# The weighted sums of a half's two groups one behind the other, with the fill between them moved behind

### Which function is being tuned?

```python
query = split_heads(q @ w_q.T + b_q)          # q: layernorm(x), 16 x 64 x 512
key = split_heads(k @ w_k.T + b_k)            # k = v = ctx, 16 x 1601 x 512
value = split_heads(v @ w_v.T + b_v)
scores = jnp.einsum('bhqd,bhkd->bhqk', query, key) / np.sqrt(D_K)
scores = jnp.where(mask == 0, jnp.float32(-1000000000.0), scores)
attn = jax.nn.softmax(scores, axis=-1)
x = jnp.einsum('bhqk,bhkd->bhqd', attn, value)
x = x.transpose(0, 2, 1, 3).reshape(B, S, D_MODEL)
return x @ w_o.T + b_o
```

### What does the change do?

In `pe_phase`, the fill that stood between the two weighted sums of a half (fill 12 in half 0, fill 10 in half 1) now stands behind the second. In VectorE's half 1, the outputs are taken ahead of emptying fill 10 instead of behind it. Half 0's order on VectorE and the order on ScalarE stay. The last batch's second half has no fills and stays as it was, so 31 halves change.

```diff
                 fill(10)
                 fill(11)
             weigh(0)
-            fill(12 - 2 * s)
             weigh(1)
-            for n in range(13 - 2 * s, NF[s]):
+            for n in range(12 - 2 * s, NF[s]):
                 fill(n)
...
                 empty(8)
                 lay("dve", dve, b, s, 3)
+                take_outputs_of()
                 empty(10)
-                take_outputs_of()
                 empty(11)
                 empty(13)
```

### Where does the old version spend its time?

The page is one execution under the profiler, slowest core; times in us unless marked ns, Lnnn a source line. Parts: engine busy times, 40 slices in busy tenths (PEclk is TensorE's granted clock), DMA queues, the critical chain, the costliest instruction groups (busy, mean ns, idle before and its releaser), DMA issues.

```text
span 1898.3 us, 46212 instructions
## 1 busy us (share of the span) xinstructions
PE 1845.3 (97%) x20639; PEld 1347.9 (71%) x20648; DVE 1019.9 (54%) x2429; ACT 742.7 (39%) x1133; POOL 53.5 (3%) x44
## 2 busy tenths in 40 slices
PE   7999999999999999999999999999999999989988
PEld 6777777777777777777777777777777775555444
DVE  6454545454545454545454545555555545556865
ACT  4243434343434343434343434343434332324454
POOL 0000000000000000000000000000000002241000
PEclk9999999999999999999999999999999999989999
DMA  5010101010202020201010101010101004424000
GB/s 197 23 49 23 49 24 49 9 64 2 71 2 71 1 71 2 70 2 60 12 56 16 57 16 56 16 51 21 46 27 45 27 1 151 156 90 135 1 17 28
DMA packets 58373, 88.54 MB, mean 47 GB/s; under 512 B 19264, under 2 KB 35648, under 8 KB 56896
## 3 DMA queue, kind: packets, MB, share of 16 engines
q1 hardware_dynamic: 58176, 85.59, 13.9%
HBM read 81.39 MB, written 4.19 MB: 45 GB/s over the span
## 4 chain that ended last, share of the span: by engine, by line
PE 92%; DVE 3%; ACT 2%; issue 2%; DMA 1%; SPq 0%; ACTq 0%; DVEq 0%
PE PS L348 23%; PE PS L349 20%; PE PS L350 20%; PE PS L419 6%; PE PS L402 6%; PE PS L438 5%; PE PS L851 5%; PE PS L882 3%; PE PS L924 1%; DMA raw<-in_w_gate 1%; PE PS L943 1%; PE PS L974 0%; PE PS L955 0%; DMA c_raw<-in_ctx 0%; ACT tern_gate L1048 0%
## 5 line engine op out<-in xcount | busy, mean ns | idle before, releaser
L348 PE MATMUL PS<-c_hi,wk_hi 128*128 128x512 f32 (+2 forms) x1024 | 374.8, 366 | 9.0 <-DVE c_lo L1527 9.0
L349 PE MATMUL PS<-c_lo,wk_hi 128*128 128x512 f32 (+2 forms) x1024 | 354.8, 347 | 0.5 <-issue 0.5
L350 PE MATMUL PS<-c_hi,wk_lo 128*128 128x512 f32 (+2 forms) x1024 | 351.5, 343 | 0.0
L348 PE MATMUL PS<-wv_hi,c_hi 128*128 128x512 f32 (+1 forms) x832 | 339.8, 408 | 0.6 <-DVE kT L501 0.6
L349 PE MATMUL PS<-wv_lo,c_hi 128*128 128x512 f32 (+1 forms) x832 | 330.1, 397 | 0.0
L350 PE MATMUL PS<-wv_hi,c_lo 128*128 128x512 f32 (+1 forms) x832 | 326.2, 392 | 0.0
L499 ACT ACTIVATE kT<-PS,bk_col 128x512 f32<-128x512 f32 (+2 forms) x176 | 111.4, 633 | 519.2 <-PE PS L350 519.2
L609 DVE CUSTOM_DVE_ANT_0 prob<-PS,nmask,nmax 128x402 f32<-128x402 f32 x384 | 221.2, 633 | 155.6 <-issue 155.6
L348 PEld LDWEIGHTS PS<-c_hi,wk_hi 128*128 128x128 f32 x1024 | 192.4, 188 | 113.1 <-issue 58.0
L541 ACT ACTIVATE prob<-prob,nmax 128x1608 f32<-128x1608 f32 x128 | 208.4, 1632 | 20.1 <-DVE nmax L609 20.1
L350 PEld LDWEIGHTS PS<-c_hi,wk_lo 128*128 128x128 f32 x1024 | 192.9, 188 | 23.5 <-issue 0.6
(11 more groups left out here) (169 smaller groups left out, 1750.5 us busy)
## 6 DMA issues: line engine op xcount, KB each, us to landing
c_raw<-in_ctx SPq DMA_DIRECT2D x31, 1024.0 KB, 5.4
c_raw<-in_ctx SPq DMA_DIRECT2D x16, 644.0 KB, 5.0
c_raw<-in_ctx SPq DMA_DIRECT2D x18, 512.0 KB, 4.4
raw<-in_w_gate SPq DMA_DIRECT2D x1, 4096.0 KB, 12.7
raw<-in_w_up SPq DMA_DIRECT2D x1, 4096.0 KB, 13.2
raw<-in_w_down SPq DMA_DIRECT2D x1, 4096.0 KB, 13.7
x_n<-in_x SPq DMA_DIRECT2D x1, 2048.0 KB, 15.6
x_res<-in_x SPq DMA_DIRECT2D x2, 1024.0 KB, 6.2
```

What stands on the lines that cost most here:

```text
L348: pe.matmul(psum, lh, rh, start=(i == 0), stop=False)
L349: pe.matmul(psum, lh, rl, start=False, stop=False)
L350: last = pe.matmul(psum, ll, rh, start=False, stop=(i == n - 1))
```

### How long did it take before?

| | |
|---|---|
| median of 3 runs | 1902.67 us (1902.36 to 1902.67) |
| profiled execution | 1900.12 us, span 1898.3 us |
| TensorE matmul busy (PE) | 1845.3 us, 97% |
| weight load busy (PEld) | 1347.9 us, 71% |
| VectorE (DVE) / ScalarE (ACT) busy | 1019.9 us, 54% / 742.7 us, 39% |
| granted TensorE clock, mean | 0.996 of full speed |
| weighted sums (L438), PE | 6656 instructions, median 219 ns, share of the ending chain 5% |
| chain that ended last | PE 92%, DVE 3%, ACT 2%, issue 2%, DMA 1% |

### What was expected?

The prediction took TensorE, starting matmuls with no wait, to bound the kernel: waits of 17 us (half 0) and 13 us (half 1) less 10 us of saved switches make it 20 us slower, 1922.5 us, range 1914 to 1930 us.

### Faster or slower?

The edit cost 2.6% of the run time.

The change made the kernel slower: 1952.88 us (1951.37 to 1956.01), against 1902.59 us, four runs each; the ratio is 1.0263, interval 1.025 to 1.0276. That is 50 us more, where 20 were forecast.

What follows compares the result with a forecast made beforehand.

Steps and rivals of the forecast that it cites:

- the premise that TensorE in the loop starts one matmul behind the other with no wait: TensorE bounds the kernel in the loop, so what the change saves or adds between its starts reaches the end in full.
- switches between f32 and fp32r saved: Two switches saved per half around the weighted sums and fill, together about 0.32 us, over 31 halves 10 us.
- half 0: scores wait for the outputs: Outputs come behind a split that hangs on the moved fill's later emptying: 1.15 us with signalling, 15 batches, 17 us.
- half 1: fill 11 waits for the emptying of fill 10: Fill 11 has fill 10's bank with no weighted sum between: a wait of 0.85 us, 15 batches, together 13 us.
- the forecast's way to a faster kernel: Both waits hidden by misread slack in VectorE's and ScalarE's order, only the switches left: 1893 us; chance of faster 0.03.

### Why was the prediction wrong?

The forecast was 1922.5 us (1914 to 1930) and the kernel took 1952.88 us. The direction was right, the time was outside the range. The step that failed is the premise that TensorE in the loop starts one matmul behind the other with no wait, so that two weighted sums in a row would take no longer than two apart. TensorE ran out of instructions inside the joined sums: 22 us more of pauses, and about 6 us of lower clock behind them, where the forecast had nothing. That is more than either wait in its sum. The kernel before already showed six such pauses (5.7 us of idle time).

**Main cause.** By the traces the loop grew by 50.0 us (first to last scores, 1514.3 to 1564.3 us). Counted from start to start of TensorE's matmuls:

| term | forecast, us | measured, us |
|---|---|---|
| switches between f32 and fp32r saved | -10 | -10.5 (0.34 in a half without a pause, 31 halves) |
| half 0: scores wait for the outputs | +17 | +15.5 (15 times) |
| half 1: fill 11 waits for the emptying of fill 10 | +13 | +14 (15 times) |
| pauses inside the weighted sums | 0 | +22 (29.3 in 15 pauses, 7.1 in 6 before) |
| same pauses in fills just behind the sums | 0 | +2 |
| lower clock behind the longest pauses | 0 | +6 (1.5 to 1.6 us in each of four halves) |

The sum is 49 us. A 16th pause, of 1.0 us, comes behind the last scores. TensorE's instructions come in blocks of 256, and its pauses in the sums stand at the same number modulo 256, to within one, in every trace. Extra matmuls that moved the loop by 128 instructions moved 15 of 16 to halves that had had none; extra ones that moved it by 256 left them in the same halves. So the pause is a wait for instructions. With both waits for other engines removed, and the sums still joined, the kernel took 1924.18 us, 23.6 us over the kernel before.

**The mechanism in numbers.** A pair of sums is 416 instructions in 2.9 us, 1.8 us for a block. From the border at which a block begins, the next one was there 3.0 to 3.7 us later in half 1, and 4.4 to 5.6 us later in those halves 0 in which a load ran at the same time (3.1 to 3.4 us in two where the packet of instructions started ahead of the load's first, and 2.3 us in one where the packet started 0.3 us ahead of the border). By the trace's DMA records the packet of 16 KB starts 0.6 to 0.9 us behind the border in half 1 and 2.0 to 2.4 us in half 0 beside the tile's load (3.4 us in batch 15, beside a larger one), and TensorE goes on 2.2 to 2.9 us behind the packet's start. With the fill between the sums (1.9 us for 24 instructions) two borders lay some 3.7 us apart: enough in half 1, where the kernel before had no pause, and not always in half 0, where it had all six. The fill between the sums was what gave the fetch its time. The Trainium skill, Runtime: NRT & Kernel Launch, section Instruction fetch mechanics, has the blocks of 256 instructions, and the traces agree (packets of 16 KB, numbers modulo 256). The same section of the Trainium skill calls the cost of a border mostly hidden: among the large matmuls of the loop it is here, but for three borders just behind a pair of sums (0.7 to 1.7 us), and inside the sums the 16 pauses cost 0.5 to 3.8 us each.

**The half 0 wait.** That the outputs, behind the split of a context tile, hold up the next scores was right: the scores started 1.2 us late in most halves 0, where 1.15 was forecast. With VectorE taking the outputs ahead of the split the kernel took 1940.05 us, 13 us less than the changed kernel by the ratios, and 15 us less in the loop by the traces.

**The half 1 wait.** Also right. In a half without a pause fill 11 started 0.96 us after fill 10's last matmul (1169.76 to 1170.72), where 1.0 was forecast. (The forecast took the 0.35 us from fill to emptying from a row of ScalarE; VectorE had the same, 1169.76 to 1170.11.) With the outputs taken first and another bank for fill 11 as well the time fell by 14 us more, to 1924.18 us.

**The switches.** Right: 0.34 us in a half that has neither a wait nor a pause (7.14 us before, 6.80 us with both waits removed), 0.32 forecast.

**The clock.** Not in the forecast. In the changed kernel the granted clock was 0.50 four times in the loop, for 3.4 us each, each time at or within 1.5 us behind the end of a pause of 2.8 us or more in the weighted sums; before the change it never was in the loop. The tie is not strict: with the loop moved by 128 instructions, two of the four pauses of 2.9 us or more in the sums were followed by no lower clock, and with the outputs taken first a pause of 1.9 us was.

**What is left without the two waits.** 1924.18 us: pauses and clock, less the switches. With the tile's load beside the sums left out as well (all but one of its 128 partitions), 1916.1 us: 8 us less, as the longest pauses and the low clock behind them went. So the forecast's way to a faster kernel, 1893 us with both waits hidden, does not exist either: with both removed the instruction supply alone keeps the change a loss.

**What stays open.** The two profiled executions differ by 55.9 us and the medians by 50.3: of the traces' difference 5.9 us lie outside the stretch that the table adds up, 2.1 ahead of it and 3.8 behind, and only the pause of 1.0 us among them is accounted for. By the medians the outputs' wait comes out as 13 us, by the traces as 15. The runs of the changed kernels spread over 5 to 8 us, and their stretches of low clock differ from run to run, in the later stages too. Whether the fetch could be had earlier was not tried, and why its packet starts later beside a load is not shown.

### What carries over to other kernels?

Long rows of very small matmuls have a limit that no wait for an engine shows. Count the instructions and not only the time: here the block behind the next border took 3.0 to 3.7 us to come, and 4.4 us or more with a large load beside it, and 256 instructions of these sums take 1.8 us. A large matmul between two such rows that looks like a needless switch may be what hides the fetch, so look in the kernel before for idle time put down to "issue" inside the small ones (5.7 us in six pauses here) before moving them together. When work is moved later, follow what is taken behind it on each engine in program order; both waits of that kind came out of the rows to within 2 us in 15.

### What did the hardware show that was not expected?

- The pause comes at the second border in a row, not at the first: the supply is about one block ahead. In the changed kernel the next packet started 0.5 us or more behind the first border where that lay 22 or more matmuls into the sums, and 0.7 to 0.9 us ahead of the sums where it lay within their first 12.
- A load of 512 KB beside the fetch delayed its packet (2.2 us behind the border against 0.7 to 0.9 without the load) and made four pauses longer by 0.8 to 1.4 us; in the changed kernel the pauses of half 0 were up to 3.0 us in batches 2 to 13 and 3.8 us in batch 15, those of half 1 up to 2.0 us.
- An f32 matmul of this size leaves two matmuls and two weight loads in the trace, which doubles its share of the instruction stream: 64 of them were a whole block. So the 104 matmuls of a weighted sum are 52 in the program and 208 instructions.
- The same extra matmuls, which all go to the same place in PSUM, took 0.11 us for each record at full clock and 0.21 us at half clock (24.4 us for 128); those of the weighted sums, spread over four tiles of 32 columns, took 0.014 us. What makes the difference was not tested.
